# Opening of the first layer and the loads of its stationary blocks, in a four-layer graph network on one core

## The chip, the cores and the metric

The kernel runs on one core of a Trainium2 chip. The metric is the device time of one execution in microseconds (us). A core has TensorE (PE; its weight loads are PEld), VectorE (DVE), ScalarE (ACT), GpSimd (POOL) and SyncE (SP). SP, ACT and POOL can each issue DMA transfers, on a queue of their own.

## The reference

The input is x, 4096 rows of 128 features, and adj, 4096 x 4096 float32, mostly zeros. Four layers follow, each with a residual and a layer norm:

```python
x = _layernorm(x + _L0_gnn_ref(x, adj, adj, W1, f1, W2, f2))
x = _layernorm(x + _L1_gnn_ref(x, adj, ff0_w, ff1_w, attn_w, g1, b1, g2, b2))
x = _layernorm(x + _L2_gnn_ref(x, adj, W, B, mu, sigma))
x = _layernorm(x + _L3_gnn_ref(x, adj, weight, bias))
```

The change touches the first one, which multiplies by adj four times:

```python
def _gwnn_layer(features, W, filt):
    xw = features @ W
    spec = filt[:, None] * (adj @ xw)
    return adj @ spec
out = _gwnn_layer(relu(_gwnn_layer(x, W1, f1)), W2, f2)
```

Later layers are an attention with adj as its mask, a product with exp(-(1/r - 1/mu)^2 / (2 sigma^2)) of the entries under 0.5, and a product followed by a maximum over neighbours.

## The kernel before

**The first layer** is four products with adj, called quarters here (p = 0 to 3 in the code). A quarter is eight units, u = 8p to 8p + 7. A unit takes four chunks of adj^T, one in each of the buffers A0 to A3 (128 x 4096 float32, 2 MB: 256 rows of adj^T by 2048 columns). The chunk is the moving operand of TensorE. The stationary operands are the two 128 x 128 blocks of the current features that belong to the chunk's rows; they lie in VS, in the slot with the buffer's number, and are copied there by a DMA from V or from Vb (a part of R), since a quarter reads the one and writes the other. Four units make one half of the output columns (h = 0, 1), held in PSUM banks 0 to 3.

**TensorE** (`first_layer`, L702 on) waits at each chunk for `a_in[b]` and `vs_in[b]`, does eight matmuls (L715), and signals `a_out[b]` with the last. Between them stand eight "rank" matmuls (L690) and eight groups of "turn" matmuls (L700) per unit, for ScalarE and VectorE, which get ready the later layers from the same chunks: ranks of the non-zero entries, one-hot masks, and the cut entries of the third layer. Before the first rank of a unit VectorE must have made the mask M01 (L1285, semaphore `mk`). After each half ScalarE copies banks 0 to 3 to OT (L1028), TensorE transposes them (L740) or multiplies them by W2 (L738, quarter 1), and ScalarE brings them to V or Vb (`rows_to`, L996 and L1001), then raises `v_ready`. TensorE does the first matmul of the next half meanwhile and then waits for the last of these copies (`ms_free`).

**SP** issues the loads in program order (`product_loads`, L354). For the first unit of a quarter it issues the four chunks, each as its buffer comes free, and only then the four loads of VS. For the other seven units it issues chunk and VS slot together. It raises nothing itself: a wait in its queue holds back all that stands behind.

```python
for b in range(NBUF):
    sp.wait_ge(a_out[b], u0)
    ...
    load_A(b, blk(0, 0, b ^ swap), 0)
sp.wait_ge(v_ready, ready - 1 if units else ready)
for b in range(NBUF):
    load_V(b, blk(0, 0, b ^ swap), v)
```

`v_ready` reaches `ready - 1` once the first half of the quarter before has been written to V or Vb. The blocks of a quarter's first unit (tiles 0 to 7) all lie in that half.

**The opening.** SP loads x^T (xT_s, 2 MB, in OT) and the first chunks; POOL loads W1, makes the constants in twenty steps (semaphore `consts`, each step waits for the one before) and then issues 17 small loads (`w_in`). TensorE computes x @ W1 in eight groups of four tiles (`features`, L677). ScalarE waits for all twenty constants, then copies the eight groups to V (`to_v`, L1039). A group's PSUM bank is used again four groups on, so TensorE stops after four groups until ScalarE copies. Then SP loads VS, and TensorE waits for all 17 loads (`w_in`) and the constants before its first chunk.

Of the kernel before, what the change touches and what calls it, by code (L numbers as in the profile page):

```python
# [5 lines left out]
P = 128  # L6
N = 4096
NT = N // P
# [7 lines left out]
RING = 64  # L16
G_SEMS = 8
QC = 1024
RANK = 200.0
# [27 lines left out]
def program(nc, x, xT, adj, adjT, W1, f1, W2, f2, ff0, ff0T, ff1T, attc, g1, b1, g2, b2,  # L47
            L2W, L2B, mu, sigma, L3W, L3b, out):
    with ExitStack() as ctx:
# [51 lines left out]
        w1_in = sem("w1_in")  # L101
        w_in = sem("w_in")
        x_in = sem("x_in")
        consts = sem("consts")
# [237 lines left out]
        def _(sp):  # L342
            sp.dma_start(xT_s[:, :], xT).then_inc(x_in, 16)

# [9 lines left out]
            def product_loads(u0, v, swap, ready, units):  # L354

                for b in range(NBUF):
                    sp.wait_ge(a_out[b], u0)
                    if units and b % 2 == 0:
                        sp.wait_ge(mk[b // 2], u0)
                    if units and b == 0:  # L360
                        sp.wait_ge(s_cut, u0)
                    load_A(b, blk(0, 0, b ^ swap), 0)
                sp.wait_ge(v_ready, ready - 1 if units else ready)
                for b in range(NBUF):
                    load_V(b, blk(0, 0, b ^ swap), v)
                sp.wait_ge(v_ready, ready)
                with sp.Fori(1, 2 * ITERS) as n:
                    h = sp.snap(n // ITERS)
                    first = sp.snap((n * 8 + h * 16) % NT, max_val=NT - 8)
                    for b in range(NBUF):  # L370
                        j = sp.snap(first + 2 * (b ^ swap), max_val=NT - 2)
                        sp.wait_ge(a_out[b], n + u0)
                        if units and b % 2 == 0:
                            sp.wait_ge(mk[b // 2], n + u0)
                        if units and b == 0:
                            sp.wait_ge(s_cut, n + u0)
                        load_A(b, j, h)
                        load_V(b, j, v)
# [149 lines left out]
        def _(pool):  # L528
            n = Run()

            def step(ins):
# [3 lines left out]

            pool.dma_start(Wt[:, 0, :], W1).then_inc(w1_in, 16)
            step(pool.memset(ident[:, :], 0.0))
            step(pool.affine_select(out=ident[:, :], in_=ident[:, :], compare_op=ALU.not_equal, fill=1.0,
                                    base=0, pattern=[[-1, P]], channel_multiplier=1))
            step(pool.memset(notid[:, :], 1.0))  # L540
            step(pool.affine_select(out=notid[:, :], in_=notid[:, :], compare_op=ALU.not_equal, fill=0.0,
# [10 lines left out]
                                    base=-(P - 1), pattern=[[0, 2], [0, 1]], channel_multiplier=1))  # L552
            rk = R[:, 0:P]
            step(pool.memset(rk, -1.0))
            step(pool.affine_select(out=rk, in_=rk, compare_op=ALU.is_gt, fill=0.0,
                                    base=0, pattern=[[1, P]], channel_multiplier=-1))
            step(pool.affine_select(out=rk, in_=rk, compare_op=ALU.not_equal, fill=RANK,
                                    base=0, pattern=[[-1, P]], channel_multiplier=1))
            step(pool.tensor_copy(rankw[:, :], rk))
            step(pool.tensor_copy(identb[:, :], ident[:, :]))  # L560
            step(pool.memset(cols[:, 5:6], EPS))
            step(pool.memset(cols[:, 7:8], HALF_SPAN + 1.5 - RANK))
            step(pool.memset(cols[:, 13:14], TINY))
            step(pool.iota(cols[:, 14:15].bitcast(I32), pattern=[[0, 1]], base=1, channel_multiplier=1))
            step(pool.tensor_copy(cols[:, 6:7], cols[:, 14:15].bitcast(I32)))
            pool.dma_start(Wt[:, 1, :], W2).then_inc(w_in, 16)
# [4 lines left out]
            for c, src in enumerate((g1, b1, g2, b2, L3b)):  # L571
                pool.dma_start(cols[:, c:c + 1], src).then_inc(w_in, 16)
            pool.dma_start(cols[:, 8:9], mu.partition_broadcast(P)).then_inc(w_in, 16)
            pool.dma_start(cols[:, 9:10], sigma.partition_broadcast(P)).then_inc(w_in, 16)
            pool.dma_start(RH[:, 0:P], ff0T[0]).then_inc(w_in, 16)
# [66 lines left out]
        def _(pe):  # L642
# [40 lines left out]
            def rank(u, c):  # L683

                w, s, g = c // 4, c % 4, 8 * u + c
                if s == 0:
                    pe.wait_ge(mk[w], u + 1)
                if g >= 2:
                    pe.wait_ge(y_act, g - 1)
                pe.matmul(bank(4 + c % 2), rankw[:, :], M01[:, w, s * BANK:(s + 1) * BANK],  # L690
                          start=True, stop=True).then_inc(y_done, 1)
# [50 lines left out]

            pe.wait_ge(x_in, 16)
            pe.wait_ge(w1_in, 16)
            features(lambda t: xT_s[:, t * P:(t + 1) * P], Wt[:, 0, :])
            pe.wait_ge(w_in, 16 * 17)
            pe.wait_ge(consts, 20)
            for p in range(4):
                first_layer(p)
                ms.n += 8  # L750
            drain()


            pe.wait_ge(fk_in, 1)
            m = misc()
            for k in range(2):
# [178 lines left out]
        def _(act):  # L935
# [6 lines left out]

            act.wait_ge(consts, 20)

# [45 lines left out]
            def rows_to(v, h, scale):  # L990

                for k in range(4):
                    act.wait_ge(ms_full, 4 * h + ms.n + k + 1)
                    m = bank(4 + k)
                    if scale is None:
                        act.activation(v[:, 16 * h + 4 * k:16 * h + 4 * k + 4, :],  # L996
                                       m.rearrange("p (t c) -> p t c", c=P), ACT.Copy).then_inc(ms_free, 1)
                        continue
                    for i in range(4):
                        t = 16 * h + 4 * k + i  # L1000
                        ins = act.activation(v[:, t, :], m[:, i * P:(i + 1) * P], ACT.Copy, scale=scale[:, t:t + 1])  # L1001
                    ins.then_inc(ms_free, 1)
                act.wait_ge(ms_free, 4 * h + ms.n + 4)
                act.sem_inc(v_ready, 1)
# [44 lines left out]

            to_v(v_of(0))  # L1050
            act.sem_inc(v_ready, 1)
            first_layer(0, ACT.Copy, (v_of(1), fcol[:, 0, :]))
            act.wait_ge(w_in, 16 * 17)
            for k in range(2):
# [207 lines left out]
        def _(dve):  # L1262
# [11 lines left out]

            dve.wait_ge(consts, 20)
            after(did(dve.tensor_scalar(diagb[:, :], ident[:, :], cols[:, 6:7], None, ALU.mult)))

            def mask01(u, w):
# [58 lines left out]

            mask01(0, 0)
            s_kept(0)
            dve.wait_ge(w_in, 16 * 17)  # L1340
            did(dve.reciprocal(cols[:, 10:11], cols[:, 8:9]))
# [56 lines left out]
            def add_misc(n0):  # L1398
# [6 lines left out]
                dve.wait_ge(ms_free, n0 + 8)  # L1405

            normalise(X, X)
            dve.sem_inc(x_ready, 1)
# [470 lines left out]
```

## Time and profile before

| | |
|---|---|
| median of 3 runs | 2705.34 us (2703.8 to 2710.47) |
| the profiled execution | 2708.88 us, of which the span is 2707.0 us |
| PE busy | 2421.1 us, 89% of the span |
| DVE busy | 1974.2 us, 73% |
| ACT busy | 969.7 us, 36% |
| mean granted clock of TensorE | 0.947 of full |
| DMA moved | 625.45 MB, 231 GB/s over the span |

The first layer takes the first 1110 us or so. The span runs from the first to the last instruction. A releaser behind "<-" is what ended an engine's wait. "PE L677 ... x32" merges 32 records; a float32 matmul of the program is two records, so eight groups of four matmuls are 64. The critical chain is read backwards from the last instruction, and "issue" in it is time in which the engine waited for nothing that the profile shows. The granted clock is 1.00 at 2.4 GHz and 0.50 at 1.2 GHz.

### The profile page before, as it was taken

The page shows a single profiled execution, that of the slowest core. Times are in us where ns is not written, and L with a number is a line of the kernel's source. Part 1 is how long each engine was busy: PE and PEld are TensorE (multiplying, and loading weights), DVE is VectorE, ACT ScalarE, POOL GpSimd, SP SyncE. Part 2 cuts the span into 40 slices and gives each one's busy share as a digit, 9 for nine tenths or more (in the row PEclk, how much of TensorE's full clock was granted, in tenths as well). Part 3 has the DMA queues.
Part 4 walks back from the last instruction along what each step waited for, and adds up shares of the span by engine and source line. Part 5 has one row for each costly group of instructions (what it writes and reads, how often), then busy time and mean ns, then how long its engine had stood idle before and what let it go on. Part 6 is the DMA issues. An engine that isn't in the chain of part 4 may idle for free.

```text
span 2707.0 us, 24600 instructions
## 1 busy us (share of the span) xinstructions
PE 2421.1 (89%) x7889; PEld 1147.5 (42%) x7889; DVE 1974.2 (73%) x3474; ACT 969.7 (36%) x1053; POOL 302.0 (11%) x398
## 2 busy tenths in 40 slices
PE   6999899989998999589999995678786999899994
PEld 4444344444444444344444443533334444333442
DVE  3766576657675776769999997757866662899987
ACT  3454545454545444520000004789992010000000
POOL 2000000000000000000000000000000004675240
PEclk8999999999999999789999997789888999999997
DMA  7989898979897999414344323166635888554521
GB/s 276 355 313 355 300 349 328 354 278 350 313 354 277 348 338 351 174 67 157 150 155 152 134 87 125 45 245 246 262 134 233 326 325 327 141 146 134 136 70 31
DMA packets 143185, 625.45 MB, mean 231 GB/s; under 512 B 13840, under 2 KB 43184, under 8 KB 89440
## 3 DMA queue, kind: packets, MB, share of 16 engines
q1 hardware_dynamic: 119392, 539.06, 54.2%
q0 software_dynamic: 19072, 51.38, 6.1%
q10 hardware_dynamic: 4608, 33.56, 2.9%
q8 instruction: 64, 1.05, 0.2%
q14 instruction: 49, 0.40, 0.0%
HBM read 522.95 MB, written 75.83 MB: 221 GB/s over the span
## 4 chain that ended last, share of the span: by engine, by line
PE 68%; DVE 13%; ACT 8%; issue 6%; DMA 3%; POOL 2%; SPq 0%; ACTq 0%; DVEq 0%; POOLq 0%
PE PS L715 32%; PE PS L821 16%; PE PS L910 8%; PE PS L888 5%; DVE OT L1771 4%; PE PS L690 2%; PE PS L700 2%; DVE R L1648 2%; DVE R L1655 2%; DVE st L1380 2%; ACT R L1182 2%; POOL V L635 1%; ACT R L1204 1%; ACT X L1071 1%; DMA VS<-R 1%
## 5 line engine op out<-in xcount | busy, mean ns | idle before, releaser
L715 PE MATMUL PS<-A,VS 128*128 128x512 f32 x2048 | 990.0, 606 | 39.0 <-DMA VS<-R 19.1
L715 PEld LDWEIGHTS PS<-A,VS 128*128 128x128 f32 x2048 | 373.7, 193 | 384.3 <-issue 361.1
L821 PE MATMUL PS<-R 128*128 128x512 f32 x1024 | 441.1, 592 | 0.0
L888 PE MATMUL PS<-A,R 128*128 128x512 fp8e4 x1536 | 340.6, 382 | 22.6 <-DVE OT L1771 21.1
L1317 DVE TENSOR_SCALAR R<-R 128x512 bf16<-128x512 bf16 x256 | 74.2, 290 | 370.8 <-ACT R L951 370.8
L951 ACT ACTIVATE R<-PS,cols 128x512 bf16<-128x512 f32 x256 | 173.6, 678 | 470.7 <-PE PS L690 470.7
L1540 DVE SCALAR_TENSOR_TENSOR R<-R,VS 128x1024 f32<-128x1024 f32 x256 | 322.7, 1280 | 17.9 <-PE PS L821 17.5
L1771 DVE TENSOR_TENSOR OT<-OT,PS 128x2048 f32<-128x2048 f32 x126 | 287.9, 2285 | 33.8 <-PE PS L888 31.2
L821 PEld LDWEIGHTS PS<-R 128*128 128x128 f32 x1024 | 193.9, 190 | 240.6 <-issue 238.4
L888 PEld LDWEIGHTS PS<-A,R 128*128 128x128 bf16 x1536 | 145.6, 98 | 217.6 <-DVE OT L1771 49.8
L1335 DVE MAX8 R<-PS 128x8 bf16<-128x128 f32 x1024 | 223.1, 281 | 0.0
L910 PE MATMUL PS<-A,VS 128*128 128x512 f32 x512 | 220.3, 592 | 2.8 <-DMA VS<-V 2.8
L860 PE MATMUL PS<-R,VS 128*128 128x512 f32 x256 | 128.8, 660 | 52.2 <-ACT R L1207 52.1
L1113 ACT ACTIVATE A<-PS 128x512 f32<-128x512 f32 x16 | 8.3, 602 | 439.7 <-PE PS L821 439.7
L627 POOL DMA_INDIRECT R<-table_d,R x156 | 148.3, 950 | 83.8 <-issue 47.1
L1067 ACT ACTIVATE rstd<-rstd 128x32 f32<-128x32 f32 x7 | 1.6, 229 | 417.5 <-DVE rstd L1385 417.5
L1325 DVE TENSOR_SCALAR R<-R 128x2048 fp8e4<-128x2048 bf16 x128 | 149.8, 1211 | 0.0
L910 PEld LDWEIGHTS PS<-A,VS 128*128 128x128 f32 x512 | 97.1, 190 | 124.1 <-issue 124.0
L590 POOL DMA_DIRECT2D onehot_d<-R x64 | 34.6, 541 | 983.7 <-DVE R L1325 959.4
L700 PEld LDWEIGHTS PS<-diagb,R 128*128 128x128 bf16 x1024 | 78.7, 98 | 146.0 <-issue 146.0
L1648 DVE TENSOR_TENSOR R<-A,R 128x2048 f32<-128x2048 f32 x32 | 72.6, 2290 | 58.3 <-ACT R L1185 56.5
L860 PE MATMUL PS<-A,VS 128*128 128x512 f32 x256 | 111.2, 592 | 3.0 <-DMA VS<-V 3.0
(237 smaller groups left out, 2478.4 us busy)
## 6 DMA issues: line engine op xcount, KB each, us to landing
A<-in_adjT SPq DMA_DIRECT2D x208, 2048.0 KB, 9.5
onehot_d<-R POOLq DMA_DIRECT2D x128, 256.0 KB, 7.2
A<-s_d SPq DMA_DIRECT2D x16, 2048.0 KB, 7.6
A<-onehot_d SPq DMA_DIRECT2D x32, 1024.0 KB, 7.1
VS<-V SPq DMA_DIRECT2D x128, 128.0 KB, 7.8
s_d<-R ACTq DMA_DIRECT2D x16, 1024.0 KB, 9.3
s_d<-OT ACTq DMA_DIRECT2D x16, 1024.0 KB, 9.1
VS<-R SPq DMA_DIRECT2D x64, 128.0 KB, 10.5
```

What stands on the lines that cost most here:

```text
L627: pool.indirect_dma_start(G[:, g_at[t] + e, :], None, table_d, bass.IndirectOffsetOnAxis(ap=ORD[:, t, e:e + 1], axis=0))\
L700: last = pe.matmul(bank(6 + c % 2)[:, k * P:(k + 1) * P], Kb[:, g % 3, k * P:(k + 1) * P], diagb[:, :], start=True, stop=True)
L715: ins = pe.matmul(bank(k), VS[:, b, jj, :], A[b][:, jj * HALF + k * BANK:jj * HALF + (k + 1) * BANK], start=it == 0 and b == 0 and jj == 0 ...
L821: last = pe.matmul(agg_bank(q, k, e), Y[:, k, s, :], QA[:, n % 4, e * BANK:(e + 1) * BANK], start=s == 0, stop=s == NT - 1)
L860: ins = pe.matmul(bank(4 * h + k), VS[:, b, jj, :], rhs, start=n % ITERS == 0 and b == 0 and jj == 0, stop=n % ITERS == ITERS - 1 and b == ...
L888: last = pe.matmul(bank(4 * (g % 2) + i), OP[:, e, j, :], hot[:, k, j % HOTS, i * BANK:(i + 1) * BANK], start=e == 0, stop=e == 2)
L910: ins = pe.matmul(bank(4 * h + k), VS[:, b, jj, :], A[b][:, jj * HALF + k * BANK:jj * HALF + (k + 1) * BANK], start=u % ITERS == 0 and b = ...
L951: act.activation(ZB[:, w, s * BANK:(s + 1) * BANK], bank(4 + c % 2), ACT.Abs, bias=cols[:, 7:8])\
L1325: dve.tensor_scalar(SB[:, w, k, :], ZB[:, w, :], HALF_SPAN + 1.5 - k, None, ALU.is_equal, saturate=False).then_inc(sb_made, 1)
L1335: last = dve.max(m8[:, w, 4 * s + k, :], bank(6 + c % 2)[:, k * P:(k + 1) * P])
L1540: dve.scalar_tensor_tensor(out=QA[:, n % 4, :], in0=W[:, k, q * QC:(q + 1) * QC], scalar=cj[:, k, s:s + 1], in1=Mt[:, s % 2, :], op0=ALU.m ...
L1771: dve.tensor_tensor(half, half, src, ALU.max).then_inc(px_free, 1)
```

## The change

The change does the following.

- **SP, first unit of quarters 1 to 3:** `v_ready >= ready - 1` is waited for first; then each buffer's chunk is followed at once by its slot of VS.
- **SP, opening:** x^T is loaded in two parts, tiles 0 to 7 (`x_in`) and the other 24 (`xb_in`), with chunk 0 between them.
- **ACT, opening:** it issues the load of W1 itself. It copies features without waiting for the constants. After the second group (tiles 0 to 7 are in V) it issues the four loads of VS; then it copies the other six groups, raises `v_ready` to 2 and waits for 12 of the constants.
- **PE, opening:** groups 0 and 1 wait for `x_in`, the others for `xb_in`. There is no wait for `w_in` or all constants before the first chunk: `consts >= 12` is waited for at the first rank matmul, `w_in` at quarter 1, `consts >= 20` after the layer.
- **POOL:** mu and sigma are loaded first (`mu_in`); the 12 constant steps that the first layer needs come first, the eight others after them.
- **DVE:** the first mask stands ahead of `diagb`, which waits for 12 constants; the reciprocals of mu and sigma wait for `mu_in` alone.

```diff
@@ block.sync @@
-            sp.dma_start(xT_s[:, :], xT).then_inc(x_in, 16)
+            def load_x(lo, hi, landed):
+
+                sp.dma_start(xT_s[:, lo * P:hi * P], xT[:, lo * P:hi * P]).then_inc(landed, 16)
...
-                for b in range(NBUF):
-                    sp.wait_ge(a_out[b], u0)
-                    if units and b % 2 == 0:
-                        sp.wait_ge(mk[b // 2], u0)
-                    if units and b == 0:
-                        sp.wait_ge(s_cut, u0)
-                    load_A(b, blk(0, 0, b ^ swap), 0)
-                sp.wait_ge(v_ready, ready - 1 if units else ready)
-                for b in range(NBUF):
-                    load_V(b, blk(0, 0, b ^ swap), v)
+                if units and u0 == 0:
+                    load_x(0, 8, x_in)
+                    load_A(0, blk(0, 0, swap), 0)
+                    load_x(8, NT, xb_in)
+                    for b in range(1, NBUF):
+                        load_A(b, blk(0, 0, b ^ swap), 0)
+                elif units:
+                    sp.wait_ge(v_ready, ready - 1)
+                    for b in range(NBUF):
+                        sp.wait_ge(a_out[b], u0)
+                        if b % 2 == 0:
+                            sp.wait_ge(mk[b // 2], u0)
+                        if b == 0:
+                            sp.wait_ge(s_cut, u0)
+                        load_A(b, blk(0, 0, b ^ swap), 0)
+                        load_V(b, blk(0, 0, b ^ swap), v)
+                else:
...
@@ block.gpsimd @@
-            pool.dma_start(Wt[:, 0, :], W1).then_inc(w1_in, 16)
+            pool.dma_start(cols[:, 8:9], mu.partition_broadcast(P)).then_inc(mu_in, 16)
+            pool.dma_start(cols[:, 9:10], sigma.partition_broadcast(P)).then_inc(mu_in, 16)
...
-            pool.dma_start(cols[:, 8:9], mu.partition_broadcast(P)).then_inc(w_in, 16)
-            pool.dma_start(cols[:, 9:10], sigma.partition_broadcast(P)).then_inc(w_in, 16)
@@ block.tensor @@
+                if g == 0:
+                    pe.wait_ge(consts, FIRST_CONSTS)
...
-            pe.wait_ge(x_in, 16)
             pe.wait_ge(w1_in, 16)
-            features(lambda t: xT_s[:, t * P:(t + 1) * P], Wt[:, 0, :])
-            pe.wait_ge(w_in, 16 * 17)
-            pe.wait_ge(consts, 20)
+            for g in range(8):
+                pe.wait_ge(x_in if g < 2 else xb_in, 16)
+                m = misc()
+                for k in range(4):
+                    t = 4 * g + k
+                    last = pe.matmul(m[:, k * P:(k + 1) * P], xT_s[:, t * P:(t + 1) * P], Wt[:, 0, :],
+                                     start=True, stop=True)
+                last.then_inc(ms_full, 1)
             for p in range(4):
+                if p == 1:
+                    pe.wait_ge(w_in, 16 * 15)
                 first_layer(p)
@@ block.scalar @@
-            act.wait_ge(consts, 20)
+            act.dma_start(Wt[:, 0, :], W1).then_inc(w1_in, 16)
...
-            to_v(v_of(0))
-            act.sem_inc(v_ready, 1)
+            for g in range(8):
+                m = misc()
+                act.activation(V[:, 4 * g:4 * g + 4, :], m.rearrange("p (t c) -> p t c", c=P), ACT.Copy).then_inc(ms_free, 1)
+                if g == 1:
+                    act.wait_ge(ms_free, 2)
+                    for b in range(NBUF):
+                        act.dma_start(VS[:, b, :, :], V[:, 2 * b:2 * b + 2, :]).then_inc(vs_in[b], 16)
+            act.wait_ge(ms_free, 8)
+            act.sem_inc(v_ready, 2)
+            act.wait_ge(consts, FIRST_CONSTS)
@@ block.vector @@
-            dve.wait_ge(consts, 20)
-            after(did(dve.tensor_scalar(diagb[:, :], ident[:, :], cols[:, 6:7], None, ALU.mult)))
...
             mask01(0, 0)
+            dve.wait_ge(consts, FIRST_CONSTS)
+            after(did(dve.tensor_scalar(diagb[:, :], ident[:, :], cols[:, 6:7], None, ALU.mult)))
             s_kept(0)
-            dve.wait_ge(w_in, 16 * 17)
+            dve.wait_ge(mu_in, 32)
```

The order of the instructions moves at two places that matter. The first is SP's queue from the end of quarter 0 to the first chunks of quarter 1 (X is the residual's input, A a chunk, VS<-R the blocks read from Vb). Before:

```order
L383 DMA X<-in_x 128x32x128
L347 DMA A<-in_adjT 128x2x2048 [waits s_cut,mk0,a_out0]
L347 DMA A<-in_adjT 128x2x2048 [waits a_out1]
L347 DMA A<-in_adjT 128x2x2048 [waits mk1,a_out2]
L347 DMA A<-in_adjT 128x2x2048 [waits a_out3]
L352 DMA VS<-R 128x256 [waits v_ready]
L352 DMA VS<-R 128x256 x3
```

And changed:

```order
L401 DMA X<-in_x 128x32x128
L352 DMA A<-in_adjT 128x2x2048 [waits mk0,s_cut,a_out0,v_ready]
L357 DMA VS<-R 128x256
L352 DMA A<-in_adjT 128x2x2048 [waits a_out1]
L357 DMA VS<-R 128x256
L352 DMA A<-in_adjT 128x2x2048 [waits mk1,a_out2]
L357 DMA VS<-R 128x256
L352 DMA A<-in_adjT 128x2x2048 [waits a_out3]
L357 DMA VS<-R 128x256
```

Slot 0 of VS stood behind the wait for `a_out3`, the last chunk of the quarter before; now it stands behind `a_out0`, and `v_ready` has moved ahead of the first chunk.

The second is ScalarE's queue from its first instruction on (Wt<-in_W1 is the load of W1, V<-PS the copy of a feature group, R<-PS the first work on a rank). Before:

```order
L1039 ACT_TABLE_LOAD [waits ms_full]
L1039 ACTIVATE V<-PS 128x512 [waits consts]
L1039 ACTIVATE V<-PS 128x512 [waits ms_full] x7
L951 ACTIVATE R<-PS,cols 128x512 [waits ms_free,y_done]
L951 ACTIVATE R<-PS,cols 128x512 [waits y_done]
```

And changed:

```order
L970 DMA Wt<-in_W1 128x128
L1080 ACT_TABLE_LOAD
L1080 ACTIVATE V<-PS 128x512 [waits ms_full] x2
L1084 DMA VS<-V 128x256 [waits ms_free]
L1084 DMA VS<-V 128x256 x3
L1080 ACTIVATE V<-PS 128x512 [waits ms_full] x6
L978 ACTIVATE R<-PS,cols 128x512 [waits ms_free,y_done,consts]
```

The table load waits for nothing now, the wait for the constants has moved behind the eight copies, and four DMA issues stand between the second and the third copy.

## Rows read from the trace of the kernel before

**Rows 1.** Waits of PE, 0 to 1130 us: engine, tile, line <- releaser: us in total, times, longest.

```profile
PE PS L715 <- DMA VS<-R: 19.1, 2, 10.2
...
PE PS L715 <- DMA VS<-V: 7.0, 1, 7.0
```

**Rows 2.** Critical chain at the starts of quarters two, three, four: start, us, what.

```profile
294.51 0.02 issue
...
294.95 12.41 DMA VS<-R
...
315.40 0.22 PE PS L690
...
565.59 0.02 issue
...
585.07 0.22 PE PS L690
...
837.96 0.02 issue
...
857.87 0.22 PE PS L690
```

**Rows 3.** The same chain in the middle of quarters one and two.

```profile
161.69 0.02 issue
...
163.78 4.14 ACT R L1001 x16
...
174.44 0.22 PE PS L690
...
435.48 0.02 issue
...
440.05 1.81 PE PS L715 x4
...
445.51 0.22 PE PS L690
```

**Rows 4.** Timeline of the opening: start, us, engine, line, operation, count, idle before.

```profile
1.45 2.53 SPq L347 DMA_DIRECT2D A<-in_adjT  x4
...
8.94 5.17 PE L677 MATMUL PS<-Wt,OT 128*128 128x128 f32 x32 [8.94 <-DMA OT<-in_xT]
...
18.70 2.06 ACT L1039 ACTIVATE V<-PS 128x512 f32<-128x512 f32 x4 [6.31 <-POOL cols L565]
...
19.34 6.72 PE L677 MATMUL PS<-Wt,OT 128*128 128x128 f32 x32 [5.23 <-ACT V L1039]
...
26.77 2.54 SPq L352 DMA_DIRECT2D VS<-V  x4
```

**Rows 5.** Critical chain at the first chunk.

```profile
28.50 4.43 DMA ff1s<-in_ff1T
...
32.97 3.78 PE PS L715 x4
...
41.62 0.22 PE PS L690
```

**Rows 6.** Busy us of each engine, granted clock, DMA share and GB/s by stretch.

```profile
2.00:4.00 2.00, 0.00 (x0) 0.00 (x0) 0.00 (x0) 0.00 (x0) 0.55 (x2) 1.00 0.88 229
12.00:14.00 2.00, 2.00 (x19) 1.92 (x18) 0.00 (x0) 0.39 (x1) 0.78 (x3) 1.00 1.04 434
20.00:22.00 2.00, 2.00 (x11) 2.00 (x11) 2.00 (x2) 1.30 (x3) 1.99 (x5) 0.50 1.02 426
...
200.00:300.00 100.00, 96.75 (x333) 45.22 (x331) 70.46 (x159) 52.92 (x67) 7.56 (x14) 1.00 0.98 365
```

**Rows 7.** Landings, 0 to 40 us: the four chunk loads (L347, min/median/max); medians of others.

```profile
DMA to landing us min/median/max: 12.4/19.2/26.7
...
VS<-V SPq DMA_DIRECT2D x4, 128.0 KB, 4.9
Wt<-in_W POOLq DMA_DIRECT2D x2, 64.0 KB, 6.5
```

More of the change, by code:

```diff
@@ L17 @@
 G_SEMS = 8
+FIRST_CONSTS = 12
 QC = 1024
@@ L102, in program @@
         w_in = sem("w_in")
+        mu_in = sem("mu_in")
+        xb_in = sem("xb_in")
         x_in = sem("x_in")
@@ L354, in product_loads @@
             def product_loads(u0, v, swap, ready, units):
-                for b in range(NBUF):
-                    sp.wait_ge(a_out[b], u0)
-                    if units and b % 2 == 0:
-                        sp.wait_ge(mk[b // 2], u0)
-                    if units and b == 0:
-                        sp.wait_ge(s_cut, u0)
-                    load_A(b, blk(0, 0, b ^ swap), 0)
-                sp.wait_ge(v_ready, ready - 1 if units else ready)
-                for b in range(NBUF):
-                    load_V(b, blk(0, 0, b ^ swap), v)
+                if units and u0 == 0:
[16 more added lines that the diff above has]
+                    for b in range(NBUF):
+                        sp.wait_ge(a_out[b], u0)
+                        load_A(b, blk(0, 0, b ^ swap), 0)
+                    sp.wait_ge(v_ready, ready)
+                    for b in range(NBUF):
+                        load_V(b, blk(0, 0, b ^ swap), v)
                 sp.wait_ge(v_ready, ready)
@@ L539, in _ @@
                                     base=0, pattern=[[-1, P]], channel_multiplier=1))
+            step(pool.memset(cols[:, 7:8], HALF_SPAN + 1.5 - RANK))
+            step(pool.memset(cols[:, 13:14], TINY))
+            rk = R[:, 0:P]
+            step(pool.memset(rk, -1.0))
+            step(pool.affine_select(out=rk, in_=rk, compare_op=ALU.is_gt, fill=0.0,
+                                    base=0, pattern=[[1, P]], channel_multiplier=-1))
+            step(pool.affine_select(out=rk, in_=rk, compare_op=ALU.not_equal, fill=RANK,
+                                    base=0, pattern=[[-1, P]], channel_multiplier=1))
+            step(pool.tensor_copy(rankw[:, :], rk))
+            step(pool.iota(cols[:, 14:15].bitcast(I32), pattern=[[0, 1]], base=1, channel_multiplier=1))
+            step(pool.tensor_copy(cols[:, 6:7], cols[:, 14:15].bitcast(I32)))
             step(pool.memset(notid[:, :], 1.0))
@@ L552, in _ @@
                                     base=-(P - 1), pattern=[[0, 2], [0, 1]], channel_multiplier=1))
[L553 to L559, printed above, removed]
             step(pool.tensor_copy(identb[:, :], ident[:, :]))
             step(pool.memset(cols[:, 5:6], EPS))
[L562 to L565, printed above, removed]
+            assert n.n == 20
             pool.dma_start(Wt[:, 1, :], W2).then_inc(w_in, 16)
@@ L754, in _ @@
             pe.wait_ge(fk_in, 1)
+            pe.wait_ge(consts, 20)
             m = misc()
@@ L998, in rows_to @@
                         continue
+                    act.wait_ge(w_in, 16 * 15)
                     for i in range(4):
@@ L1048, in to_v @@
                 act.sem_inc(v_ready, 1)
-            to_v(v_of(0))
-            act.sem_inc(v_ready, 1)
+            for g in range(8):
[3 more added lines that the diff above has]
+                    act.wait_ge(ms_free, 2)
+                    for b in range(NBUF):
+                        act.dma_start(VS[:, b, :, :], V[:, 2 * b:2 * b + 2, :]).then_inc(vs_in[b], 16)
+            act.wait_ge(ms_free, 8)
+            act.sem_inc(v_ready, 2)
+            act.wait_ge(consts, FIRST_CONSTS)
             first_layer(0, ACT.Copy, (v_of(1), fcol[:, 0, :]))
-            act.wait_ge(w_in, 16 * 17)
+            act.wait_ge(w_in, 16 * 15)
+            act.wait_ge(consts, 20)
             for k in range(2):
@@ L1405, in add_misc @@
                 dve.wait_ge(ms_free, n0 + 8)
+            dve.wait_ge(consts, 20)
             normalise(X, X)
```

## The prediction

> **What bounds the kernel now.** I looked first at who makes TensorE wait in the first layer. It is TensorE's work almost throughout, and no wait for a chunk of adj is in that view; what it does show is waits for VS, 19.1 us in two places and 7.0 us in one [rows 1]. The critical chain puts these at the starts of quarters two, three and four: the last chunk ends at 294.51, and until 307.4 the chain runs through a load of VS that SP issued only at 294.95, behind the last chunk load [rows 2]. Then I read the middle of a quarter, where the results are brought out in the same way but chunk and VS are loaded together; there the chain runs through ScalarE's copies alone [rows 3]. Last came the opening, in the timeline and the chain: features at 8.94, a stop until ScalarE copies at 18.70 (released by POOL's last constant), features again at 19.34, VS issued from 26.77, and the first chunk at 32.97, held by the last of the small loads [rows 4, 5].
>
> I count against the profiled execution (2708.88 us, span 2707.0). The median of the runs, 2705.34, is 3.5 us lower; the terms are differences and I take them off either.
>
> **Part 1: VS at a new quarter.** Measure each opening from the end of the last chunk to the start of the second rank matmul (same instructions everywhere). Before, quarter starts: 315.40 - 294.51 = 20.89, 585.07 - 565.59 = 19.48, 857.87 - 837.96 = 19.91 [rows 2]. Mid-quarter: 174.44 - 161.69 = 12.75 in quarter one, where ScalarE scales sixteen tiles in 4.14 us; quarter three does the same. In quarter two, 445.51 - 435.48 = 10.03 [rows 3]. With VS loaded beside its chunk nothing distinguishes a quarter start from its own mid-quarter: SP's new wait for `v_ready` is met about 100 us earlier, at mid-quarter, so nothing queues behind it. Gains: 20.89 - 12.75 = 8.14; 19.48 - 10.03 = 9.45; 19.91 - 12.75 = 7.16. Sum **24.8 us**. ScalarE's copies are late next. The three small ACTIVATEs on `ff0` after quarter one stand ahead of the first rank's work and stay in its wait for TensorE; if not, they cost about 1 us.
>
> **Part 2: the opening.** Chunk 0 was issued at 1.45 and landed 12.4 later, at 13.85; by then x^T (2 MB) and chunk 0 (2 MB) had come in [rows 4, 7]. The change has the same 4 MB ahead of the end of x^T's second part, so that lands at about **13.85**. The first part (0.5 MB) is in by about 4 to 5, as 229 GB/s for 2 us is 0.46 MB [rows 6], surely by 8.9. W1 now comes over ACT's queue; the bound from POOL's loads is 6.5 us after the issue, about 8. So groups 0 and 1 are through before 12, whatever TensorE's clock.
>
> What does a group cost? The second four ran 6.72 us, 1.68 each [rows 4], at a granted clock of 0.50 (1.2 GHz) [rows 6]. In 12 to 14 us TensorE did 19 records in 2 us, 0.84 us for a group's eight [rows 6]: 2.4 GHz. TensorE will be idle before 13.85, so it starts at the low level. When does it rise? The first batch began at 8.94 and was at the high rate by 12, after 3 us of work; the second worked 6.7 us without it. I take the middle, 4.8 us: 2.86 groups at the low level, 3.14 x 0.84 = 2.6 us for the rest, and the features end at 13.85 + 7.4 = **21.3**. Ends: 20.4 with a rise after 3 us, 23.9 with none.
>
> Is all else there by 21.3? All constants were made by 18.7 [rows 4] and 12 come earlier. Chunk 0 is there before 13.85, since x^T's second part stands behind it, and chunk 1 after another 5 us. VS: group 1 full by 11.6 at worst, copied by 12.5, four issues of 0.6 us (2.54 for four on SP [rows 4]), each landing 4.9 (VS) to 6.5 us (W) later [rows 7]: slot 0 by 19.0, slot 3 by 21.4 and not needed for 20 us more. ScalarE's four issues hold it until about 15, while TensorE's groups 2 to 5 have four free banks; that costs nothing. The mask waits for chunk 0 only. The small loads of `w_in`, which held the start before, are hidden by 250 us of quarter one; POOL's two loads put ahead of its constants cost at most their two issues, within the 2.6 us of slack.
>
> Start of the first chunk: 32.97 - 21.3 = 11.7 us earlier. Besides, it ran at the low level: 41.62 - 32.97 = 8.65 us to the second rank [rows 5], against 445.51 - 440.05 = 5.46 where the clock was high [rows 3]. With no pause between features and chunk it stays high: 3.2 more. Opening **14.9 us** (ends 9.1, with features and chunk low throughout, and 15.8).
>
> **Sum:** 24.8 + 14.9 = 39.7 us. Profiled 2669.2, median 2705.34 - 39.7 = **2665.6 us**. What follows the layer moves up unchanged. Ends of part 1: if SP's queue still came late at one start, 7 less; if after the shorter stall a start opened as fast as quarter two's, 12.75 - 10.03 = 2.7 more at each of the two others. Ends of the sum: 24.8 - 7 + 9.1 = 26.9 and 24.8 + 5.4 + 15.8 = 46.0.
>
> **Rivals.**
> *VS from ScalarE held behind the chunks.* The engines that move the data are shared; 6 MB of chunks are queued from SP, the last issued before 3.98 and landing 26.7 later, at 30.2 or so [rows 4, 7]. If VS came in only behind them, TensorE would start at about 30.2, at the low level: opening 2.8, total 27.6, time 2677.7. Against: the small loads from POOL landed in 6.5 us and less while those chunks were in flight [rows 7]. The Trainium skill, DMA: Bandwidth & Descriptors, section Queues, rings and completion order, has each engine go round between queue rows packet by packet, but has a semaphore's increment land only after every earlier write of that engine across its queues. By the first half the VS loads overtake; by the second their completion could be held by chunk writes already begun, and the sum would be this rival's only if that reached to the end of the chunk queue.
>
> *The transfers become the bound (slower than before).* The stalls at the quarter starts also let loads catch up. A unit lasts (565.59 - 440.05) / 4 = 31.4 us [rows 2, 3], and 200 to 300 us shows the DMA engines at 0.98 and 365 GB/s [rows 6]: 11.5 MB a unit. If a unit's loads needed longer than its matmuls, every one of 32 units would wait. To be slower than before by over 0.3% (8 us) the 39.7 us must be lost as well: 47.8 / 32 = 1.5 us a unit, a rate under 349 GB/s. Then 2714 us or more. Against: no wait for a chunk in rows 1's view, and 434 GB/s in the opening [rows 6].
>
> *It does not do what it says at the quarter starts*, say because SP reaches the pair late for `s_cut` or `mk`: then only the opening counts, 2690.4 us. Against: those waits stood there before, and chunk 0 of the quarter was early.
>
> *Another wait in the opening* (constants, W1, DVE's mask) takes the whole of its gain: 24.8 alone, 2680.5 us.
>
> **How the numbers follow.** Forecast 0.81 (its own range 2660 to 2673); VS held or another wait in the opening 0.11; quarter starts unchanged 0.03; transfers 0.02; nothing measurable for causes I don't see 0.03. The range 2658 to 2681 takes the ends of the sum (46.0 off: 2659.3; 26.9 off: 2678.4), the runs' own scatter and the opening's rivals. About 0.3%, 8 us, is what can be told from no change: faster 0.95, same 0.03, slower 0.02.
>
> **What would show it.** In the new profile no wait of L735 (the new number of L715) for VS; second rank 12.7, 10.0 and 12.7 us after the end of the last chunk at the quarter starts; features of groups 2 to 7 from about 13.9 in one piece; the first chunk at 20.4 to 23.9, not 32.97, with 5.5 us to its second rank if the clock held; first layer shorter by 40 us and all behind it as long as before. Wrong would be: x^T's second part past 15 us, a chunk wait anywhere in the layer, or VS slot 0 past 22 us.

## The result

| | before | changed |
|---|---|---|
| median of the runs | 2704.57 us (2702.94 to 2710.47) | 2672.26 us (2663.64 to 2674.3) |
| profiled span | 2707.0 us | 2661.6 us |
| mean granted clock, profiled | 0.947 | 0.957 |

The ratio is 0.9867, with a 95% interval of 0.9851 to 0.9883: 1.3% faster, 32 us between the medians. Two more comparisons gave 0.9854 (0.984 to 0.9868) and 0.9863 (0.9848 to 0.9878), 38.4 and 36.7 us. The profiled pair differs by 45.4 us, more than any pair of medians; of this 38.7 us lie in the first layer, whose successor's first matmuls (L758, now L785) start at 1072.8 instead of 1111.5.

### The profile page after: what moved, and what is told of

Its sections match the earlier page's. It is cut to its first block, busy times and chain, and to the rows that moved or that the text cites. A ratio compares the mean times of both kernels' runs of the same rounds, so it can differ in the third digit from the quotient of the medians.

```text
span 2661.6 us, 24559 instructions
## 1 busy us (share of the span) xinstructions
PE 2400.3 (90%) x7824; PEld 1136.6 (43%) x7889; DVE 1974.3 (74%) x3474; ACT 969.9 (36%) x1053; POOL 303.5 (11%) x397
## 4 chain that ended last, share of the span: by engine, by line
PE 69%; DVE 13%; ACT 9%; issue 6%; DMA 2%; POOL 1%; SPq 0%; ACTq 0%; DVEq 0%; POOLq 0%
PE PS L735 32%; PE PS L848 17%; PE PS L937 8%; PE PS L915 5%; DVE OT L1808 4%; PE PS L720 2%; DVE R L1685 2%; DVE R L1692 2%; DVE st L1416 2%; ACT R L1219 2%; PE PS L710 1%; POOL V L653 1%; ACT R L1241 1%; ACT X L1108 1%; PE PS L695 1%
## 5 line engine op out<-in xcount | busy, mean ns | idle before, releaser
L735 PE MATMUL PS<-A,VS 128*128 128x512 f32 x2048 | 982.2, 601 | 15.1 <-ACT R L1029 10.5
L735 PEld LDWEIGHTS PS<-A,VS 128*128 128x128 f32 x2048 | 370.2, 191 | 351.9 <-issue 327.8
L1577 DVE SCALAR_TENSOR_TENSOR R<-R,VS 128x1024 f32<-128x1024 f32 x256 | 322.7, 1280 | 17.8 <-PE PS L848 17.0
L1808 DVE TENSOR_TENSOR OT<-OT,PS 128x2048 f32<-128x2048 f32 x126 | 288.0, 2285 | 31.9 <-PE PS L915 29.6
```

The source lines that it names most:

```text
L735: ins = pe.matmul(bank(k), VS[:, b, jj, :], A[b][:, jj * HALF + k * BANK:jj * HALF + (k + 1) * BANK], start=it == 0 and b == 0 and jj == 0 ...
L1577: dve.scalar_tensor_tensor(out=QA[:, n % 4, :], in0=W[:, k, q * QC:(q + 1) * QC], scalar=cj[:, k, s:s + 1], in1=Mt[:, s % 2, :], op0=ALU.m ...
L1808: dve.tensor_tensor(half, half, src, ALU.max).then_inc(px_free, 1)
```

## The profile after

L735 is the chunk matmul now (L715 before), L710 the rank (L690), L769 the features (L677), L1029 the scaled copy (L1001). First the waits of PE in the first layer (engine, tile, line <- releaser: us in total, times, longest):

```profile
PE PS L735 <- ACT R L1029: 10.5, 4, 2.6
PE PS L769 <- DMA OT<-in_xT: 6.6, 1, 6.6
PE PS L769 <- DMA Wt<-in_W: 5.9, 1, 5.9
PE PS L760 <- ACT OT L1056: 3.3, 6, 0.6
```

The load of VS is gone from the list [rows 1]. In its place ScalarE's scaled copies release TensorE four times instead of twice, 2.6 us each. Now the critical chain at the starts of quarters two, three and four:

```profile
280.78 0.02 issue
...
283.23 3.78 ACT R L1029 x14
...
287.05 2.05 PE PS L735 x2
...
293.52 0.22 PE PS L710
...
543.71 0.02 issue
...
553.74 0.22 PE PS L710
...
806.40 0.02 issue
...
819.14 0.22 PE PS L710
```

From the end of the last chunk to the second rank this takes 293.52 - 280.78 = 12.74, 10.03 and 12.74 us, where it took 20.89, 19.48 and 19.91 [rows 2]. The chain runs through L1029 now, as in mid-quarter [rows 3]. The middle of quarter one in the same view:

```profile
149.66 0.02 issue
...
160.71 0.22 PE PS L710
```

This took 11.05 us, 12.75 before [rows 3]. The gain lies in TensorE's work behind the copies: 4.78 us from there to the second rank (155.93 to 160.71), 6.47 before (167.97 to 174.44). The granted clock in the middle of that work is 1.00 here and was 0.50 before:

```profile
156.00:158.00 2.00, 1.95 (x5) 0.92 (x7) 0.00 (x0) 0.69 (x1) 0.00 (x0) 1.00 1.03 434
```

The same view of the kernel before:

```profile
169.00:171.00 2.00, 2.00 (x4) 1.01 (x3) 0.29 (x1) 0.69 (x1) 0.00 (x0) 0.50 1.00 424
```

Then the timeline of the opening, and the chain at the first chunk:

```profile
5.94 3.78 PE L769 MATMUL PS<-Wt,OT 128*128 128x128 f32 x16 [5.94 <-DMA Wt<-in_W]
8.05 0.60 ACT L1080 ACTIVATE V<-PS 128x512 f32<-128x512 f32 x1 [5.39 <-PE PS L769]
...
10.39 2.50 ACTq L1084 DMA_DIRECT2D VS<-V  x4
...
16.36 7.76 PE L769 MATMUL PS<-Wt,OT 128*128 128x128 f32 x48 [6.64 <-DMA OT<-in_xT]
...
17.21 0.29 POOL L571 TENSOR_SCALAR_AFFINE_SELECT notid<-notid 128x128 f32<-128x128 f32 x1
...
23.96 5.62 PE L735 MATMUL PS<-A,VS 128*128 128x512 f32 x12
```

```profile
1.86 14.46 DMA OT<-in_xT
...
24.12 1.81 PE PS L735 x4
...
29.58 0.22 PE PS L710
```

ScalarE copies the first group at 8.05, not at 18.70, and issues VS at 10.39 to 12.9. TensorE waits for x^T's second part, and the first chunk starts at 24.12 by the chain (23.96 in the timeline), straight after the features, not at 32.97 [rows 4, 5]. It takes 5.46 us to the second rank, as long as at the high clock [rows 3]. The landings of the four slots of VS (minimum, median, maximum after the issue), and the stretches in which the DMA engines slackened (busy us by engine, granted clock, DMA share, GB/s):

```profile
DMA to landing us min/median/max: 7.9/10.2/15.2
```

```profile
6.00:7.00 1.00, 1.00 (x5) 1.00 (x6) 0.00 (x0) 0.00 (x0) 0.00 (x0) 1.00 0.61 246
7.00:8.00 1.00, 1.00 (x6) 1.00 (x6) 0.00 (x0) 0.00 (x0) 0.00 (x0) 1.00 0.56 164
```

```profile
18.00:20.00 2.00, 2.00 (x12) 2.00 (x11) 2.00 (x1) 0.60 (x1) 1.95 (x1) 1.00 1.03 418
...
22.00:24.00 2.00, 2.00 (x21) 2.00 (x20) 0.00 (x0) 1.27 (x3) 1.69 (x4) 1.00 1.02 411
```

Slot 0 is there at 18.3. In 6 to 8 us the share is 0.61 and 0.56, with five transfers still to land on SP's queue; it was 0.99 over these two microseconds in the kernel before. That is a candidate for what delayed x^T's second part; mu_late below tests it. The last two rows show the features: 12 records in 18 to 20, 21 in 22 to 24. The granted clock reads 1.00 in both rows, but the pace nearly doubles, so I read the rise of the clock from the records.

## The experiments

Each was compared with the kernel before in runs on the same chip. "Layer" is the start of the next layer's first matmuls (L758 of the kernel before) in the profile, and "first chunk" is read from the timeline. after_again and after_third are the changed kernel once more, x_first_again is x_first once more; the first profile of the changed kernel has 24.0 and 1072.8 in these columns.

| kernel | median, us | before beside it | ratio (95%) | first chunk | layer |
|---|---|---|---|---|---|
| quarters_only | 2681.09 | 2705.51 | 0.9905 (0.9891 to 0.9919) | 34.2 | 1087.9 |
| opening_only | 2694.47 | 2705.51 | 0.9954 (0.9941 to 0.9967) | 24.0 | 1097.5 |
| after_again | 2667.10 | 2705.51 | 0.9854 (0.9840 to 0.9868) | 23.2 | 1071.9 |
| x_first | 2662.48 | 2705.51 | 0.9841 (0.9827 to 0.9855) | 17.6 | 1068.3 |
| mu_late | 2668.07 | 2704.72 | 0.9863 (0.9849 to 0.9878) | 22.1 | 1070.9 |
| x_first_mu_late | 2663.53 | 2704.72 | 0.9851 (0.9836 to 0.9866) | 17.8 | 1068.4 |
| vs_from_sp | 2682.66 | 2704.72 | 0.9924 (0.9909 to 0.9939) | 32.7 | 1085.8 |
| evict_after_consts | 2677.65 | 2704.72 | 0.9899 (0.9884 to 0.9914) | 32.6 | 1085.0 |
| no_w_wait | 2703.29 | 2704.89 | 0.9993 (0.9983 to 1.0003) | 31.6 | 1107.7 |
| after_third | 2668.21 | 2704.89 | 0.9863 (0.9848 to 0.9878) | 24.3 | 1073.3 |
| x_first_again | 2663.24 | 2704.89 | 0.9844 (0.9829 to 0.9859) | 17.6 | 1067.4 |

### The two parts, each alone

**quarters_only** is the kernel before with the new branch for quarters 1 to 3:

```diff
+                if units and u0 > 0:
+                    sp.wait_ge(v_ready, ready - 1)
+                    for b in range(NBUF):
...
+                        load_A(b, blk(0, 0, b ^ swap), 0)
+                        load_V(b, blk(0, 0, b ^ swap), v)
```

> The kernel before with part 1 alone: in the first unit of quarters 1 to 3 each slot of VS is loaded behind its chunk. My theory (the two parts are independent, each worth what its own wait showed): the three quarter starts take 12.7, 10.0 and 12.7 us from the end of the last chunk to the second rank matmul instead of 20.9, 19.5 and 19.9, the opening is as before (first chunk at 33.0), the first layer ends 24.8 us earlier, and the median is 24.8 below the kernel before, ratio 0.991. Rival (transfers become the bound once the stalls that let them catch up are gone): waits for chunks appear in quarters 1 to 3 and less than 15 us is gained. Rival (the opening did nearly all of it): under 10 us.

The start of quarter two in the critical chain, and two of PE's waits in the layer:

```profile
295.68 0.02 issue
...
308.41 0.22 PE PS L701
```

```profile
PE PS L726 <- ACT R L1012: 10.4, 4, 2.6
PE PS L726 <- DMA ff1s<-in_ff1T: 9.5, 1, 9.5
```

308.41 - 295.68 = 12.73, and four waits for the copies; the other two starts take 10.03 and 12.72. 24.4 us were gained between medians, 24.8 expected. In the profile the layer is 23.6 us shorter: 24.8 at the three starts, less 1.2 because the last small load, and with it the first chunk, came at 34.2 and not at 33.0. No wait for a chunk has appeared, so the transfers did not become the bound.

**opening_only** puts the four loads of VS back behind the four chunks of a quarter:

```diff
                         load_A(b, blk(0, 0, b ^ swap), 0)
-                        load_V(b, blk(0, 0, b ^ swap), v)
+                    sp.wait_ge(v_ready, ready - 1)
+                    for b in range(NBUF):
+                        load_V(b, blk(0, 0, b ^ swap), v)
```

> The changed kernel with the loads of VS at quarter starts put back behind the four chunks. My theory: first chunk at 24, second rank at 29.6, quarter starts at 20 us each as before; 12.0 us gained, ratio 0.9955. Rival (the profiled run of the changed kernel flatters the opening, which varies with the clock): 6 to 9 us.

PE's waits in the layer:

```profile
PE PS L736 <- DMA VS<-R: 19.5, 2, 10.1
PE PS L736 <- DMA VS<-V: 7.1, 1, 7.1
```

11.0 us were gained between medians, 12.0 expected, and the old waits for VS are back. In the profile the layer is 14.0 shorter: 12.0 by the second rank, and 1.7 more in the middle of quarter one, which took 11.0 us here too. 24.4 + 11.0 = 35.4, and both together gave 38.4 on the same chip: the parts add, within the scatter.

> The changed kernel itself, on the chip of the other three. The first comparison gave 32.3 us between the medians and 45.2 between the two profiled spans, of which 38.8 lie in the first layer. Theory: the first layer's part is steady (36 to 39 us in any profile), and the rest of the 45.2 is scatter of later stages that differs from run to run; median gain 33 to 39 us, and equal to quarters_only plus opening_only within 3 us. Rival: something behind the layer has become slower by 4 to 6 us, which the profiled pair hides; then a second profile shows it in one stage, and the median gain stays at 32.

38.4 us between medians, within the 33 to 39, and 3.0 more than the sum of the parts, the edge of what I allowed. The layer is at 1071.9, 1 us from the first profile's; its 39.6 us of gain are just above the 36 to 39 that I gave. The rival, a stage behind the layer that got slower, has nothing for it.

### What held x^T's second part

**mu_late** moves POOL's first two loads behind the first 12 constants:

```diff
-            pool.dma_start(cols[:, 8:9], mu.partition_broadcast(P)).then_inc(mu_in, 16)
-            pool.dma_start(cols[:, 9:10], sigma.partition_broadcast(P)).then_inc(mu_in, 16)
             step(pool.memset(ident[:, :], 0.0))
...
             step(pool.affine_select(out=notid[:, :], ...
+            pool.dma_start(cols[:, 8:9], mu.partition_broadcast(P)).then_inc(mu_in, 16)
+            pool.dma_start(cols[:, 9:10], sigma.partition_broadcast(P)).then_inc(mu_in, 16)
```

> The changed kernel with POOL's loads of mu and sigma moved from its start to behind the first 12 constants. In the changed kernel the DMA engines' share falls to 0.61 and 0.56 in 6 to 8 us with chunks still queued, and x^T's second part lands at 16.3 instead of 13.85; before the change the share there was 0.99. Theory (those two broadcasts of single elements get in the way): the share stays above 0.9, the part lands at 13.9 to 14.5, the first chunk starts 2 us earlier, and the median falls 2 us. Rival 1 (W1 over ScalarE's queue, or the split of x^T, does it): the dip stays and nothing changes. Rival 2: the later reciprocals of mu and sigma hold VectorE, and what is gained is lost in the first unit.

The same stretches as above, and the timeline:

```profile
6.00:7.00 1.00, 1.00 (x6) 1.00 (x6) 0.00 (x0) 0.00 (x0) 0.00 (x0) 1.00 1.09 385
7.00:8.00 1.00, 1.00 (x7) 1.00 (x6) 0.00 (x0) 0.51 (x1) 0.00 (x0) 1.00 0.94 377
```

```profile
14.42 7.86 PE L769 MATMUL PS<-Wt,OT 128*128 128x128 f32 x48 [5.32 <-DMA OT<-in_xT]
...
22.12 5.62 PE L735 MATMUL PS<-A,VS 128*128 128x512 f32 x12
...
23.88 0.17 DVE L1377 RECIPROCAL cols<-cols 128x1 f32<-128x1 f32 x1 [5.25 <-DMA cols<-in_sigma]
```

The dip is gone from 6 to 8 us (1.09 and 0.94) and the part lands at 14.4, as the theory said; in the six profiles that have the two broadcasts in front and chunk 0 ahead of this part, it landed at 15.4 to 16.3. The dip moved with the broadcasts, which POOL issues at 15.97 and 16.85 here:

```profile
20.00:21.00 1.00, 1.00 (x11) 1.00 (x10) 0.00 (x0) 0.70 (x2) 0.58 (x4) 1.00 0.49 173
21.00:22.00 1.00, 1.00 (x11) 1.00 (x10) 0.00 (x0) 0.70 (x2) 1.00 (x3) 1.00 0.49 171
```

So the price was moved behind x^T, and not removed. The first chunk starts at 22.12. The second rank starts at 27.7, against 29.6, 28.8 and 29.9 in the three profiles of the changed kernel; the layer is 1.0 to 2.4 us shorter than in these, and the median isn't lower than after_again's. The 2 us that I expected in the median did not show. So the broadcasts' part in the late landing is settled; what it is worth at the end is too little to be measured.

### x^T ahead of chunk 0

**x_first** changes SP's first loads:

```diff
                     load_x(0, 8, x_in)
-                    load_A(0, blk(0, 0, swap), 0)
                     load_x(8, NT, xb_in)
+                    load_A(0, blk(0, 0, swap), 0)
```

> The changed kernel with the second part of x^T loaded ahead of chunk 0. In the changed kernel that part landed at 16.3, 2.5 us later than forecast, and held the features. Theory A (bytes in order): it now lands at about 9 to 11.5, the features end at 15 to 17 with the clock rising on the way, chunk 0 lands at 14 to 16.5, and the first chunk starts when slot 0 of VS is there (18.3 in the changed kernel), 5.8 us earlier than 24.1; the constants (12 of them at 17.5) allow that. 3 to 6 us faster than the changed kernel. Rival B: the pause between features and first chunk lets the clock fall and the first chunk runs at 1.2 GHz, which gives 3 us back: 0 to 3 us faster. Rival C: ScalarE's four DMA issues hold its copies of groups 2 to 5 and TensorE stops at group 6, so the start is no earlier than 22: under 2 us.

```profile
10.82 6.96 PE L769 MATMUL PS<-Wt,OT 128*128 128x128 f32 x48 [1.60 <-DMA OT<-in_xT]
...
15.83 1.26 DVE L1319 TENSOR_SCALAR R<-A 128x2048 bf16<-128x2048 f32 x1 [15.83 <-DMA A<-in_adjT]
...
17.62 1.97 PE L735 MATMUL PS<-A,VS 128*128 128x512 f32 x4
...
23.08 0.38 PE L710 MATMUL PS<-R,rankw 128*128 128x512 bf16 x1
```

The features run from 10.82 and end at 17.6, and the first chunk follows without a pause; chunk 0 has been there since 15.83. The start is 6.5 us earlier than in the first profile of the changed kernel, 5.6 than in after_again. The median is 4.6 us lower than after_again's, where A expected 3 to 6. There was no pause, so rival B had no place; C's stop at group 6 did not come. Since the intervals of the two ratios overlap, the pair was run once more.

> The changed kernel once more, for the comparison with x_first on one chip and a third profile. First layer's last event at 1071 to 1074; median 35 to 39 us below the kernel before; what follows the layer takes 1588 to 1596 us, as in the ten profiles so far, without a trend.

All three came as expected: the layer at 1073.3, a median 36.7 us below the kernel before, and 1592.5 us for what follows the layer.

> x^T ahead of chunk 0, once more. If its gain is real: first chunk at 17.5 to 18, first layer 3.5 to 4.5 us shorter than the changed kernel, median 3 to 6 us below it. If the first comparison was scatter of later stages: medians within 2 us although the layer is shorter.

5.0 us between medians, as expected, and 5.9 in the layer, more than the 3.5 to 4.5. The two comparisons agree, so x_first is faster than the changed kernel by about 5 us, 0.2%; each comparison alone is at the edge of what its interval tells. Here the next limits show in the timeline:

```profile
17.55 1.96 PE L735 MATMUL PS<-A,VS 128*128 128x512 f32 x4 [0.61 <-DMA VS<-V]
...
20.50 2.29 DVE L1326 SCALAR_TENSOR_TENSOR R<-A 128x2048 f32<-128x2048 f32 x1
```

TensorE waits 0.6 us for slot 0 of VS and 1.0 us for the twelfth constant (L571); neither wait is in the first profile of this kernel. The start has no slack left there: slot 0, the constants and the features are ready within a microsecond or two of each other.

> Both edits: x^T ahead of chunk 0, and mu and sigma behind the first 12 constants. If the broadcasts cause the dip, x^T's second part lands at 9.5 instead of 10.8 and chunk 0 at 14 instead of 15.8. The features then end at 16 to 16.5 and the first chunk starts 1 us before x_first's 17.6; but mu and sigma land at about 23 to 25, where x_first's VectorE took them at 22.0, so up to 1.5 us is lost again. Within 1.5 us of x_first either way, 4 to 6 below the changed kernel.

It is no faster than x_first (2663.5 against 2662.5 and 2663.2 in the other comparisons, layer 1068.4 against 1068.3 and 1067.4), and the start is not 1 us earlier, as expected: x^T is there at 9.2 now, but slot 0 of VS, at 17.7, held the start by 2.6 us in this profile.

### Two pieces of the opening taken back

**vs_from_sp:** ScalarE raises `v_ready` after the second group instead of issuing the loads, and SP, which has issued its chunks, loads the four slots:

```diff
                     for b in range(1, NBUF):
                         load_A(b, blk(0, 0, b ^ swap), 0)
+                    sp.wait_ge(v_ready, 1)
+                    for b in range(NBUF):
+                        load_V(b, 2 * b, v)
...
                 if g == 1:
                     act.wait_ge(ms_free, 2)
-                    for b in range(NBUF):
-                        act.dma_start(VS[:, b, :, :], ...
+                    act.sem_inc(v_ready, 1)
```

> The changed kernel with the first four slots of VS loaded by SP, behind the chunks in its queue, as soon as tiles 0 to 7 are in V. My theory of the opening (a load from a second queue overtakes, one from SP's own queue waits for the chunks): SP issues them at about 10.5, slot 0 lands at 29 to 31, the first chunk starts there instead of at 24, at 1.2 GHz after a pause of 5 us; 6 to 9 us slower than the changed kernel. Rival (the engines are shared, so it makes no difference which queue): slot 0 at 18 to 20 and the same time.

```profile
9.77 6.37 SPq L357 DMA_DIRECT2D VS<-V  x4
...
32.72 3.75 PE L738 MATMUL PS<-A,VS 128*128 128x512 f32 x4 [9.24 <-DMA VS<-V]
```

They were issued at 9.77 to 16.1. The first slot landed at 32.6, 1.0 us after the last chunk, and kept TensorE waiting until 32.72. ScalarE's, issued at 10.39, was there at 18.3, ahead of chunk 1 (22.0). The start is later than I gave (29 to 31), and the loss larger: 13.0 us in the layer against 6 to 9. The start is 8.6 later, and the second rank, at 40.7 instead of 29.6, 11.1 later, as the first chunk ran at half the pace after the wait (3.75 us for four records, 1.81 in the changed kernel); another 1.9 come behind that. The rival is out. With the loads in SP's queue, nothing of the opening's earlier start is left (32.7 against 33.0).

**evict_after_consts** puts `act.wait_ge(consts, 20)` back before ScalarE's first copy.

> The changed kernel, in which ScalarE again waits for all 20 constants before its first copy of features. The constants are made at 22.1 in the changed kernel. My theory: copies start at 22.2, VS is issued at 23.5 and slot 0 lands at 30 to 31; TensorE stops after group 3 and resumes at 22.8, its features end at about 29; first chunk at 31, at 1.2 GHz: 8 to 11 us slower than the changed kernel, which is most of what the opening gained. Rival (x^T's second part is what holds the opening, and the constants are nearly hidden): under 3 us.

```profile
23.44 5.68 PE L769 MATMUL PS<-Wt,OT 128*128 128x128 f32 x32 [3.95 <-ACT V L1081]
...
23.81 2.50 ACTq L1085 DMA_DIRECT2D VS<-V  x4
...
32.63 2.72 PE L735 MATMUL PS<-A,VS 128*128 128x512 f32 x4 [3.51 <-DMA VS<-V]
```

Copies start at 22.7, VS is issued at 23.8, the features end at 29.1, and the wait for slot 0 ends at 32.63. The layer is 12 us longer than in the changed kernel, against 8 to 11: slot 0 landed 8.7 us after its issue, at 32.5, later than the 30 to 31 that I gave. The two pieces are therefore not two gains: without either one the whole earlier start is lost, and only together do they give it.

### The wait that the chain named

**no_w_wait** is the kernel before, in which TensorE waits for the small loads at quarter 1, not at the first chunk:

```diff
-            pe.wait_ge(w_in, 16 * 17)
             pe.wait_ge(consts, 20)
             for p in range(4):
+                if p == 1:
+                    pe.wait_ge(w_in, 16 * 17)
```

> The kernel before with one wait moved: TensorE waits for the 17 small loads at quarter 1 and ScalarE where it scales by f1, not before the first chunk. VectorE still waits for them before the reciprocals. My theory (slot 0 of VS lands at 31.5 to 32 in the kernel before, just ahead of the last small load at 32.9): first chunk 1 us earlier, and the median within 0.1% of before. Rival (the small loads were what held the opening, as the chain says): 5 us or more.

```profile
26.89 2.51 SPq L352 DMA_DIRECT2D VS<-V  x4
...
31.64 7.46 PE L715 MATMUL PS<-A,VS 128*128 128x512 f32 x12 [5.45 <-DMA VS<-V]
```

The first chunk starts at 31.64, 1.3 us earlier, and waits for VS. The median is 1.6 us lower, which its interval does not tell from nothing; the profile's layer is 3.8 us shorter, 2.5 of it by the second rank (39.1 against 41.6): the eight records ahead of it took 3.60 us, 4.44 before. The chain of the kernel before named the small loads with 4.43 us [rows 5], but slot 0 of VS had landed only at 31.8 there, 1.1 us before the last of them at 32.9.

## Why the prediction was right

**The time.** 2665.6 was forecast, 2672.3, 2667.1 and 2668.2 were measured; the range was 2658 to 2681. As a gain, 39.7 us were forecast, and 32.3, 38.4 and 36.7 measured between medians. Both parts of the sum went the way forecast.

**Part 1, the quarter starts (24.8).** Right in mechanism and size: 8.15, 9.45 and 7.17 us in the chain, 24.8 together; alone, 24.4 between medians. What made it safe is that the trace of before showed the same work opened in the other way, in mid-quarter, so no duration had to be guessed.

**Part 2, the opening (14.9).** Right in mechanism, too large by 2.9: second rank at 29.58 against 41.62, 12.0 us. By its steps:

- *x^T's second part at 13.85:* 16.32. The prediction had named "past 15 us" as a sign of being wrong, and this sign came, though the sum held. The step that failed is "POOL's two loads put ahead of its constants cost at most their two issues". I had looked for their price on POOL, and it was paid by the DMA engines. mu_late shows it: without them the part lands at 14.4; what the last half microsecond is, no run shows. On POOL there was a price too, but nothing waited for it: the twelve constants were there at 17.5, all twenty at 22.1, not by 18.7.
- *Six groups in 7.4 us:* 7.76. The clock rose on the way; 12 records in 2 us at first, 21 at the end. One reading behind the 7.4 was off: the second batch of the kernel before did see the rise, in its last microsecond (granted clock 0.79 in 25 to 26 us), and not after 6.7 us of work without it.
- *First chunk at the high clock (3.2):* 5.46 us to the second rank, exactly that. With the two delays above it started at 24.12, just outside the 20.4 to 23.9 that were given.
- *Slot 0 of VS by 19.0 at worst:* 18.3, though the landing took 7.9 us and not 4.9 to 6.5. The landing was set too short, and ScalarE's copy, two microseconds sooner than its bound, made up for it. Slot 3 was there at 27.4 and not by 21.4, which cost nothing.

**Mid-quarter one** gave 1.7 us that I had not counted, by the clock, and mid-quarter three 0.2. 24.8 + 12.0 + 1.7 + 0.2 = 38.7, all of what the layer gained. These 1.9 us are luck and not the change's doing: in after_again, the same kernel, the middle of quarter one took 12.7 us as before, and the start of quarter two 11.0. That the layer's 38.7 came within 1 us of the 39.7 owes something to this.

**"What follows the layer moves up unchanged"** is true of its instructions, and holds on average. From L758's start to the end of the span, thirteen profiles of ten kernels, all with the same instructions there, took 1588.8 to 1596.6 us: the kernel before 1595.5, the changed one 1588.8, 1592.3 and 1592.5, and x_first alone 1589.6 and 1596.6. This scatter of 8 us is as large as the 0.3% that I named, and large enough for what lies between the profiled pair's 45.4 us and the layer's 38.7. The granted clock goes with it: behind the layer, the four shortest profiles spent 214 to 221 us at 0.50, the four longest 227 to 238. In the first comparison three of the changed kernel's four runs took 2671.9 to 2674.3 us at a mean granted clock of 0.952, while its eight runs in the other two took 2662.9 to 2669.7 at 0.953 to 0.957. So 32.3 against 38.4 and 36.7 is likely the same scatter; what moves the clock in these stages no run shows.

**The rivals.** VS held behind the chunks did not happen from ScalarE's queue; vs_from_sp is that rival built, and cost the whole earlier start: 2682.7 us, where the rival was priced at 2677.7. So the choice of queue mattered. The rule of the Trainium skill (DMA: Bandwidth & Descriptors, Queues, rings and completion order) has both halves: queues go round packet by packet, and a completion waits for earlier writes. The runs here bear out the first: 7.9 us from ScalarE's queue against 22.8 from SP's (9.77 to 32.6), for the same 128 KB at nearly the same moment; the second half can have lengthened the former, and no run here separates that. Transfers as the bound: no wait for a chunk in any profile, with 0.92 of the DMA engines' time taken in 300 to 1060 us. Another wait in the opening: partly, 2.5 us of x^T.

## What to carry to other kernels

When a stall is to go, look for a place in the same trace where the same work opens without it, and measure both from the same two instructions: that gives the gain with no assumption. A chain names only the last of the waits that end together; before you remove it, find when the one before it ends (here 1.1 us earlier, and removing the named wait moved the start by 1.3 us). Count an early small transfer against what is in flight on the shared DMA engines, not only against the engine that issues it, and issue a load that must overtake a queue from another queue. Even so it is not there at once: under the chunk loads, slot 0 took 7.5 to 8.7 us from ScalarE's queue in nine profiles, and 5.0 us from SP's in the kernel before, when only the last chunk's final 3.5 us lay ahead of it.

## What the runs showed of the hardware

- Two broadcasts of one element to 128 partitions (mu, sigma, from POOL at 1.5 and 2.3 us) took the DMA engines' share down to 0.61, 0.56 and 0.84 in the three microseconds from 6 to 9, with 2 MB loads queued; moved to 16.0 and 16.9 us in mu_late, the share was 1.09, 0.94 and 1.00 there, and 0.49 in 20 to 22. Being small is not enough for it: the five loads of 0.5 KB that POOL issues at 25.2 to 27.4 in the changed kernel (g, b, L3b, a different element to each partition) leave the share at 0.94 to 1.07 from 25 to 31 us. How the broadcasts do it was not looked into.
- GpSimd's first `affine_select` came 10.3 to 13.0 us after the instruction before it in all thirteen profiles. It started at 14.4 to 16.1 where the two broadcasts stood ahead of it, and at 12.1 to 13.5 where they did not. In x_first_again, where it started at 16.06, the constants behind it held TensorE for 1.0 us.
- The clock rose at different points of the same work: quarter one's middle opened in 12.7 us in x_first and in 11.0 in x_first_again, which are the same kernel. A profiled difference of 1 to 2 us at one such place is no effect of a change until a second profile has it.
